# A bidirectional selective scan with a gate net in plain fp32: no split parts, other units for the background steps, first replicas by TensorE

## The diff under test

h1, w1, select and the rows of B and C become plain fp32 tensors; the products with minus_sign and minus_ident, the high parts and the copies that made them go. net0 and BC become steps of one part. The units of most background steps and loads are others, some results now lie at half units (between the two halves of the unit's decay), and GpSimd makes the input terms of units 3, 7, 11, 14, 15 of 16. The sum of states comes one unit later. In the opening, the first two blocks of delta and u are replicated by TensorE with a selector (spread) into PSUM and copied by ScalarE and VectorE, in place of DMAs; the net's weights are finished ahead of the first softplus; and a few products are added ahead of TensorE's first steps (keep_busy).

```diff
--- before.py
+++ after.py
@@ -45,9 +45,8 @@
     QUADS = 4
     NH = 8
     NCG = 8
-    GPSIMD_UNITS = (3, 7, 10, 11, 15)
+    GPSIMD_UNITS = (3, 7, 11, 14, 15)
     BX_AHEAD = 3
-    BELOW = 1 - 2.0 ** -11
     LEAD = 9
     assert D == P and F == BANK and HALVES == 2 and GROUPS == 16
     assert NB > 2 and UNITS % NCG == 0 and UNITS % NH == 0 and QUADS == BLOCKS == SETS
@@ -82,39 +81,37 @@
     ORDER = ((0, 1, 2, 3), (1, 0, 2, 3))
     U = UNITS
     body = [
-        (0, (9, 9, 9, 9), (9,), "net1", 2, 0), (0, (10, 10, 10, 10), (10,), "net1", 3, 0),
-        (0, (10,), (10,), "u", 1, 0), (0, (10,), (10,), "u", 1, 1), (0, (11, 11, 12, 12), (12,), "net2", 0, 0),
-        (0, (13, 14), (13, 14), "net0", 1, 1), (0, (14, 15), (14, 15), "net0", 0, 1),
-        (0, (15, 16), (15, 16), "net0", 2, 1), (0, (16, 17), (16, 17), "net0", 3, 1),
-        (1, (17,), (17,), "turn", 0, 0), (1, (17,), (17,), "turn", 0, 1), (1, (18,), (18,), "delta", 0, 0),
-        (1, (19,), (19,), "delta", 0, 1), (0, (20, 20, 20, 20), (20,), "net1", 0, 1),
-        (0, (21, 21, 21, 21), (21,), "net1", 1, 1), (1, (21, 22), (21, 22), "BC", 0, 0),
-        (0, (22, 22, 22, 22), (22,), "net1", 2, 1), (1, (), (23, 23), "log", 0, 0), (1, (), (23, 23), "log", 0, 1),
-        (1, (24, 25), (24, 25), "BC", 0, 1), (0, (25, 25, 25, 25), (25,), "net1", 3, 1),
-        (0, (26, 26, 27, 27), (27,), "net2", 0, 1), (1, (27,), (27,), "u", 0, 0), (1, (27,), (27,), "u", 0, 1),
-        (1, (28, 29), (28, 29), "net0", 0, 0), (1, (29, 30), (29, 30), "net0", 1, 0),
-        (1, (30, 31), (30, 31), "net0", 2, 0), (1, (31, U), (31, U), "net0", 3, 0),
-        (1, (U + 1,), (U + 1,), "delta", 1, 0), (1, (U + 2,), (U + 2,), "delta", 1, 1),
-        (1, (U + 3, U + 4), (U + 3, U + 4), "BC", 1, 0), (1, (U + 4, U + 4, U + 4, U + 4), (U + 4,), "net1", 0, 0),
-        (1, (U + 5, U + 6), (U + 5, U + 6), "BC", 1, 1), (0, (U + 6,), (U + 6,), "store", 0, 0),
-        (0, (U + 6,), (U + 6,), "store", 0, 1), (1, (), (U + 7, U + 7), "log", 1, 0),
-        (1, (), (U + 7, U + 7), "log", 1, 1), (1, (U + 8, U + 8, U + 8, U + 8), (U + 8,), "net1", 1, 0)]
+        (0, (9, 10, 11, 11), (9,), "net1", 2, 0), (0, (9, 10, 11, 11), (11,), "net1", 3, 0),
+        (0, (12,), (11,), "u", 1, 0), (0, (12,), (11,), "u", 1, 1), (0, (12,), (12,), "net0", 1, 1),
+        (0, (12, 13, 14, 15), (13,), "net2", 0, 0), (0, (15,), (13.5,), "net0", 0, 1),
+        (0, (15,), (14.5,), "net0", 2, 1), (1, (16,), (16,), "turn", 0, 0), (0, (16,), (16.5,), "net0", 3, 1),
+        (1, (16,), (16.5,), "turn", 0, 1), (1, (16,), (17,), "delta", 0, 0), (1, (16,), (17.5,), "delta", 0, 1),
+        (0, (16, 18, 20, 21), (20.5,), "net1", 0, 1), (0, (19, 20, 20, 21), (20.5,), "net1", 1, 1),
+        (1, (21,), (21,), "BC", 0, 0), (1, (), (21, 21), "log", 0, 0), (0, (21, 22, 23, 25), (24,), "net1", 2, 1),
+        (1, (22,), (22,), "BC", 0, 1), (1, (), (24, 24), "log", 0, 1), (0, (24, 25, 25, 25), (25,), "net1", 3, 1),
+        (1, (25,), (26,), "u", 0, 0), (0, (25, 26, 28, 30), (27,), "net2", 0, 1), (1, (31,), (28.5,), "net0", 0, 0),
+        (1, (30,), (27,), "u", 0, 1), (1, (31,), (30,), "net0", 1, 0), (1, (31,), (31,), "net0", 2, 0),
+        (1, (U,), (31.5,), "net0", 3, 0), (1, (U,), (U + 0.5,), "delta", 1, 0), (1, (U,), (U + 1,), "BC", 1, 0),
+        (1, (U + 3,), (U + 3,), "delta", 1, 1), (1, (U + 1, U + 1, U + 4, U + 6), (U + 4.5,), "net1", 0, 0),
+        (1, (U + 4,), (U + 5.5,), "BC", 1, 1), (0, (U + 6,), (U + 5.5,), "store", 0, 0),
+        (0, (U + 7,), (U + 6,), "store", 0, 1), (1, (), (U + 5.5, U + 6), "log", 1, 0),
+        (1, (), (U + 6, U + 7), "log", 1, 1), (1, (U + 8, U + 8, U + 8, U + 8), (U + 8,), "net1", 1, 0)]
 
     AT = dict(
-        statistics=9, aggregate=10, rough_rstd=11, inverse=11, normalise=(13, 16), exp_0=20, small_0=21,
-        store_bc_0=26, softplus_0=24, silu=28, gate_y=U + 3, exp_1=U + 5,
-        small_1=U + 6, skip_term=U + 5, softplus_1=U + 8, store_bc_1=U + 8, load_delta_0=(26, 26, 31, U),
-        load_delta_1=(10, 10, 15, 16), load_u_0=(28, 28, 28, 29), load_u_1=(11, 11, 11, 13), 
-        load_residual=14, load_x=20, store=U + 7, set_ahead=3, sum=3)
+        statistics=9, aggregate=11, rough_rstd=12, inverse=12, normalise=(15.5, 16), exp_0=19, small_0=19,
+        store_bc_0=21, softplus_0=24, silu=28, gate_y=U + 3, exp_1=U + 4,
+        small_1=U + 3, skip_term=U + 5, softplus_1=U + 7, store_bc_1=U + 2, load_delta_0=(25, 27, U, U + 1),
+        load_delta_1=(9, 12, 17, 17), load_u_0=(26, 27, 27, 28), load_u_1=(12, 11, 12, 14), 
+        load_residual=21, load_x=26, store=U + 4, set_ahead=3, sum=4)
 
     start = [
         (1, (), (), "turn", 0, 0), (1, (), (), "turn", 0, 1), (1, (), (), "delta", 0, 0),
         (1, (), (), "delta", 0, 1), (1, (), (), "BC", 0, 0), (1, (), (), "BC", 0, 1),
-        (1, (U, U), (U, U), "net0", 0, 0), (1, (U, U + 1), (U, U + 1), "net0", 1, 0),
-        (1, (U + 1, U + 1), (U + 1, U + 1), "net0", 2, 0), (1, (U + 2, U + 2), (U + 2, U + 2), "net0", 3, 0),
+        (1, (U,), (U + 1,), "net0", 0, 0), (1, (U,), (U + 1,), "net0", 1, 0),
+        (1, (U + 1,), (U + 2,), "net0", 2, 0), (1, (U + 2,), (U + 3,), "net0", 3, 0),
         (1, (U + 3,), (U + 3,), "delta", 1, 0), (1, (U + 4,), (U + 4,), "delta", 1, 1),
-        (1, (U + 4, U + 5), (U + 4, U + 5), "BC", 1, 0), (1, (U + 4, U + 4, U + 4, U + 4), (U + 4,), "net1", 0, 0),
-        (1, (U + 6, U + 7), (U + 6, U + 7), "BC", 1, 1), (1, (), (U + 7, U + 7), "log", 1, 0),
+        (1, (U + 4,), (U + 4,), "BC", 1, 0), (1, (U + 5, U + 5, U + 5, U + 5), (U + 5,), "net1", 0, 0),
+        (1, (U + 6,), (U + 6,), "BC", 1, 1), (1, (), (U + 7, U + 7), "log", 1, 0),
         (1, (), (U + 7, U + 7), "log", 1, 1), (1, (U + 8, U + 8, U + 8, U + 8), (U + 8,), "net1", 1, 0)]
     end = [step for step in body if step[0] == 0]
     SETUP = 3
...
@@ -128,12 +125,11 @@
 
 
         ident = sb("ident", [P, P])
-        select = sb("select", [P, SETS, P], F32R)
+        select = sb("select", [P, SETS, P])
         gather = sb("gather", [P, CH])
-        minus_ident = sb("minus_ident", [P, P], F32R)
         skip_diag = sb("skip_diag", [P, P])
         w0 = sb("w0", [P, F])
-        w1 = sb("w1", [P, FM, F], F32R)
+        w1 = sb("w1", [P, FM, F])
         w2 = sb("w2", [P, FM, D])
         w_delta = sb("w_delta", [D, 2, D])
         w_bc = sb("w_bc", [D, 2, P])
...
@@ -395,13 +385,13 @@
             def first_batch():
 
                 store_bc(0, 0)
-                for g in range(2):
-                    load_delta(0, 0, g)
+                after(sp, delta_ready, 1)
+                spread_block(sp, d_rep, delta, slot_of(D_TWICE, 0, 2), 2, d_rep_loaded)
+                after(sp, u_ready, HALVES)
+                spread_block(sp, u_rep, u, slot_of(U_TWICE, 0, 2), 2, u_rep_loaded)
                 sp.wait_ge(bc_stored, 16)
                 spread_set(C_rep[:, 0, :], 0, S, C_rep_loaded[0])
                 spread_set(B_sb[:], 0, 0, B_sb_loaded)
-                spread_block(sp, d_rep, delta, slot_of(D_TWICE, 0, 2), 2, d_rep_loaded)
-                after(sp, u_ready, HALVES)
                 spread_block(sp, u_rep, u, slot_of(U_TWICE, 0, 3), 3, u_rep_loaded)
                 spread_block(sp, d_rep, delta, slot_of(D_TWICE, 0, 3), 3, d_rep_loaded)
                 spread_set(C_rep[:, 1, :], 0, S + SL, C_rep_loaded[1])
@@ -584,10 +574,12 @@
                         .then_inc(z_taken, 1)
                 elif step == "BC":
 
-                    rows = slice(4 * S * arg + 2 * S, 4 * S * (arg + 1))
-                    act.copy(bc_parts[rows, cols(half)], src[rows, :]).then_inc(bc_ready, 1)
+                    after(act, B_rep_ready, UNITS // BLOCKS * b + SETS * (arg - 1))
+                    after(act, bc_stored, 16 * (2 * b + arg - 1))
+                    rows = slice(2 * S * arg, 2 * S * (arg + 1))
+                    act.copy(bc[rows, cols(half)], src[rows, :]).then_inc(bc_ready, 1)
                 elif step == "net0":
-                    act.activation(h1_lo[:, arg, :], src[:], ACT.Relu, scale=sign[:, 0:1]).then_inc(h1_lo_ready, 1)
+                    act.activation(h1[:, arg, :], src[:], ACT.Relu, scale=sign[:, 0:1]).then_inc(h1_ready, 1)
                 elif step == "net1":
                     act.activation(h2[:, arg, :], src[:], ACT.Relu, scale=s_net[:, 1:2]).then_inc(h2_ready, 1)
                 elif step == "net2":
@@ -597,26 +589,6 @@
 
                     act.copy(x_res[:, half * TH:(half + 1) * TH, :], src[:].rearrange("p (j d) -> p j d", d=D))\
                         .then_inc(out_ready, 1)
-
-            def high_bc(b, arg, half, bank):
-
-                after(act, bc_full, HALVES * (2 * b + arg) + half + 1)
-                after(act, B_rep_ready, UNITS // BLOCKS * b + SETS * (arg - 1))
-                rows = slice(4 * S * arg, 4 * S * arg + 2 * S)
-                act.copy(bc_parts[rows, cols(half)], work[bank][rows, :])
-                after(act, bc_stored, 16 * (2 * b + arg - 1))
```

(145 more changed lines are left out.)

12 lines of the change are left out of this document (2 added, 10 removed).

## The program it belongs to

```python
def _selective_scan(x, x_proj_w, dt_proj_w, dt_proj_b, A_log, Dp):   # 16 states for each of 128 channels
    A = -jnp.exp(A_log)
    dbc = jnp.einsum('bld,nd->bln', x, x_proj_w)
    delta, Bm, Cm = jnp.split(dbc, [DT_RANK, DT_RANK + D_STATE], axis=-1)      # 32, 16, 16
    delta = jax.nn.softplus(jnp.einsum('blr,dr->bld', delta, dt_proj_w) + dt_proj_b)
    deltaA = jnp.exp(delta[..., None] * A)
    BX = delta[..., None] * Bm[:, :, None, :] * x[..., None]
    _, hs = jax.lax.associative_scan(comb, (deltaA, BX), axis=1)   # h = deltaA * h + BX
    return jnp.einsum('blds,bls->bld', hs, Cm) + Dp * x

xn = _layernorm(x)
s = scan(xn, forward weights) + scan(xn[:, ::-1], backward weights)[:, ::-1]
h = jnp.concatenate([xn, -xn], axis=-1)
h = jax.nn.relu(s0 * (h @ (+-1 from k0))) * 2      # 256 -> 512
h = jax.nn.relu(s1 * (h @ (+-1 from k1))) * 2      # 512 -> 512
g = _silu(s2 * (h @ (+-1 from k2)))                # 512 -> 128
out = x + s * g
```

## Where the time went without the edit

| What | Value |
|---|---|
| Time, median of 3 runs (lowest to highest) | 1031.96 us (1031.15 to 1032.39) |
| Profiled execution: own time, span | 1021.07 us, 1019.2 us |
| Busy: DVE, POOL, PE, ACT | 878.8, 869.0, 737.7, 678.4 us |
| Mean granted TensorE clock | 0.826 of full speed |
| ACT copies of 32x512: bc_parts L588, bc L609, bc_parts L606 | 18.4, 17.2, 17.2 us |
| net1 (L1013), high and remainder products, x256 each | 129.9, 122.9 us |
| net2 (L1020), plain fp32, 64 products in 128 records | 72.2 us |
| Chain that ended last, by engine | PE 38%, ACT 21%, DVE 18%, issue 16% |

### One profiled run, no edit

The page is one execution under the profiler, slowest core; times in us unless marked ns, Lnnn a source line. Parts: engine busy times, 40 slices in busy tenths (PEclk is TensorE's granted clock), DMA queues, the critical chain, the costliest instruction groups (busy, mean ns, idle before and its releaser), DMA issues.

```text
span 1019.2 us, 11303 instructions
## 1 busy us (share of the span) xinstructions
PE 737.7 (72%) x2476; PEld 317.1 (31%) x2476; DVE 878.8 (86%) x923; ACT 678.4 (67%) x1097; POOL 869.0 (85%) x417
## 2 busy tenths in 40 slices
PE   5377777768767777777768777777787877868754
PEld 2133323323233332423224233242323424233311
DVE  5489899898989989899798988989888898789894
ACT  5377777677765867667676776667767577675552
POOL 3199989998989898898898988899988999789795
PEclk9579798988889788897778877797878977888786
DMA  2836646392744728365362845538264471734620
GB/s 48 211 104 165 208 114 181 102 255 81 180 161 127 222 70 235 97 171 200 100 193 81 208 149 138 156 100 255 83 172 153 116 228 62 213 111 126 199 83 21
DMA packets 71680, 149.69 MB, mean 147 GB/s; under 512 B 12904, under 2 KB 38376, under 8 KB 71664
## 3 DMA queue, kind: packets, MB, share of 16 engines
q1 hardware_dynamic: 71088, 147.95, 50.8%
q10 hardware_dynamic: 576, 1.57, 0.7%
HBM read 76.07 MB, written 6.29 MB: 81 GB/s over the span
## 4 chain that ended last, share of the span: by engine, by line
PE 38%; ACT 21%; DVE 18%; issue 16%; POOL 2%; ACTq 2%; DMA 1%; DVEq 1%; SPq 0%; POOLq 0%
DVE h L869 13%; PE work L1013 10%; ACT decay L564 9%; PE y L967 7%; PE work L1020 4%; PE work L1003 3%; PE work L989 3%; ACT h_hi L615 2%; PE work L1007 2%; PE work L993 2%; PE y L975 2%; ACT bc L609 1%; PE work L998 1%; ACT x_in L639 1%; PE work L983 1%
## 5 line engine op out<-in xcount | busy, mean ns | idle before, releaser
L869 DVE TENSOR_TENSOR_SCAN h<-decay,h 128x512 f32<-128x512 f32 x512 | 613.4, 1238 | 73.3 <-ACT decay L564 67.8
L511 POOL TENSOR_TENSOR ch<-h,C_rep 128x1024 f32<-128x1024 f32 x256 | 601.9, 2367 | 87.3 <-DVE h L869 79.8
L564 ACT ACTIVATE decay<-d_rep,neg_A 128x512 f32<-128x512 f32 x512 | 343.6, 687 | 136.0 <-DVE h L869 107.4
L847 DVE TENSOR_TENSOR h<-u_rep,B_rep 128x1024 f32<-128x1024 f32 x176 | 211.5, 1202 | 24.3 <-PE B_rep L956 12.6
L498 POOL TENSOR_TENSOR h<-u_rep,B_sb 128x1024 f32<-128x1024 f32 x80 | 189.0, 2362 | 47.7 <-DMA u_rep<-u 37.8
L967 PE MATMUL y<-ch,gather 128*32 128x512 f32 x1024 | 156.4, 739 | 31.7 <-POOL ch L511 31.7
L1013 PE MATMUL work<-h_hi,w 128*128 128x512 f32 x256 | 129.9, 507 | 18.7 <-DVE delta L830 16.2
L1013 PE MATMUL work<-h_lo,w 128*128 128x512 f32 x256 | 122.9, 480 | 0.0
L1007 PE MATMUL work<-h_hi,minus_sign 128*128 128x512 f32 x64 | 38.3, 599 | 74.8 <-ACT h_hi L615 74.0
L592 ACT ACTIVATE h<-work,s_net 128x512 f32<-128x512 f32 x64 | 43.6, 682 | 71.4 <-PE work L1013 71.4
L1003 PE MATMUL work<-xnT,w 128*128 128x512 f32 x128 | 84.1, 746 | 5.7 <-DVE skip_diag L801 5.7
(11 more groups left out here) (98 smaller groups left out, 673.7 us busy)
## 6 DMA issues: line engine op xcount, KB each, us to landing
d_rep<-delta SPq DMA_DIRECT2D x256, 128.0 KB, 3.5
C_rep<-bc_rows SPq DMA_DIRECT2D x64, 512.0 KB, 4.0
B_sb<-bc_rows SPq DMA_DIRECT2D x64, 512.0 KB, 4.5
u_rep<-u SPq DMA_DIRECT2D x244, 128.0 KB, 2.8
x_in<-in_x SPq DMA_DIRECT2D x8, 512.0 KB, 6.0
x_res<-in_x SPq DMA_DIRECT2D x8, 512.0 KB, 6.9
out<-x_res SPq DMA_DIRECT2D x16, 256.0 KB, 2.3
bc_rows<-bc SPq DMA_DIRECT2D x16, 128.0 KB, 2.4
```

Source lines behind the costliest of these rows:

```text
L511: pool.tensor_tensor(ch[:, s % NCG, :], h[:, s % NH, :], C_rep[:, t % RING, :], ALU.mult)\
L564: act.activation(decay[:, k, :], d_rep[:, slot, steps(s, k)[1]], ACT.Exp, scale=neg_A[:, d, at:at + 1])\
L847: dve.tensor_tensor(h[:, s % NH, :], u_rep[:, slot, :], B_rep[:], ALU.mult).then_inc(bx_ready, 1)
L869: dve.tensor_tensor_scan(into, a, into, initial, ALU.mult, ALU.add).then_inc(scanned[k], 1)
```

## On the chip

Faster: a run takes 5.9% less time than it did.

The changed kernel takes 968.85 us (965.07 to 969.88, 4 runs) against 1031.56 us before: ratio 0.9408, 95% interval 0.9362 to 0.9454, 62.7 us less. Its profiled execution took 969.2 us, span 967.4 us.

The account below looks back on a forecast made before the run. The steady loop was taken as a ping-pong of VectorE's scans and ScalarE's exponentials, with only VectorE's idle time able to shrink. 1032 - 34 - 7 + 2 = 993, taken as 995 us for the new order; range 974 to 1018.

Parts of the forecast that it names:

- VectorE cannot shrink, only its idle time can: Steady loop: VectorE is busy 879 us of 1019, the change takes nothing off its loop, so only idle time can fall.
- A third of VectorE's idle time goes, 4.5 us a batch, since split work leaves ScalarE and TensorE: Steady loop: a third of VectorE's 14 us idle a batch goes, 4.5 us, or 34 us in seven and a half batches.
- B's copies double, a microsecond more per set, mostly hidden: TensorE's copies of B double from 48.2 us, mostly under the unit whose input term GpSimd makes.
- net1 costs TensorE the same, as a plain product took two records of about 0.5 us, as the two parts did: TensorE's net1 products: plain fp32 should cost the same as the high and remainder parts.
- The opening gives 7 us: Opening: replicas by TensorE, a product and a copy per half, shorten VectorE's waits for u's first blocks, saving 7 us.
- The end gives 2 us back: Kernel end: GpSimd gets one more input term in the last four units, costing at worst 2 us.
- The steps' new order may put ScalarE behind late products: Background steps: their new order may delay ScalarE, the reason given for taking 995 us instead of the summed 993.
- The strongest case for a slower kernel: Loop: VectorE waits out B_rep's doubled products, 64 times 1 us, and ScalarE stands at moved net1 results: 1040 us; slower 0.06.

## Review

### Why the gain was forecast too small, step by step

The main cause of the measured 62.7 us is the new placement of the steps: with plain fp32 and the new opening but the old units the kernel takes 1016.65 us, with the new units 968.85. In VectorE's waits these 47.8 us are 31.8 us less for B's copies (40.4 to 8.6), 10.8 less for GpSimd's softplus product (10.8 to none) and 8.7 less for decay (43.3 to 34.6). One move counts for more than half: with the backward softplus alone put back late, the changed kernel takes 996.56 us, 27.7 more. Its last step, the log halves, holds two PSUM banks that net1 needs next; when GpSimd's product for them is late, net1 starts late, ScalarE waits in order for its result with decay behind it, and VectorE's scans wait for decay, 56.0 us in place of 34.6.

The placement's share depends on the order in which the parts are added. Starting from the changed kernel, ScalarE's removed work put back costs 32.9 of the 62.7 us. So the relief and the placement need each other, and the new placement with the split kept was not tried.

- "VectorE cannot shrink, only its idle time can": right. It was busy 878.8 us and is busy 879.3, and the profiled span fell by 51.8 us.
- "A third of VectorE's idle time goes, 4.5 us a batch, since split work leaves ScalarE and TensorE": this is the step that failed, in size and in attribution. In the traces a middle batch went from 121.6 to 115.5 us, 6.1 us. And taking out the split work alone gave 1022.35 us, ratio 0.9977 (0.9937 to 1.0017), nothing that can be told from zero, and middle batches of 121.7 us. ScalarE did lose 66.1 us of work in that run, but TensorE was not relieved: it was busy 821.0 us in place of 737.7, and ScalarE stood 135.0 us for net1's results where it had stood 71.4. The two nearly cancel. The relief counts where the order lets it: put back in the new order, ScalarE's work cost 32.9 us. That is close to the forecast 34 us by luck: the 34 were an estimated third of VectorE's waits and counted on a relief of TensorE that did not come.
- "B's copies double, a microsecond more per set, mostly hidden": wrong. Their busy time went from 48.2 to 129.3 us, 1.3 us more per set, and with the copies made as one fp32r product each in the changed kernel the time was 947.31 us, so that the dearer copies cost 21.5 us. They are hidden only from VectorE, whose wait for them was 8.6 us; ScalarE's wait for net1's results was 70.4 us with them and 37.1 without. In the old order VectorE's wait for the copies rose from 12.6 to 42.0 us, which by itself takes back the 24.8 us that its wait for decay lost.
- "net1 costs TensorE the same, as a plain product took two records of about 0.5 us, as the two parts did": wrong. The records of the two parts overlap. In the kernel before they start 0.23 us apart at full clock (372.95, 373.18, 373.42 us), so that a pair takes 0.47 us; in the changed kernel 24 records of plain fp32, 12 products, took 10.75 us at a granted clock of 1.00, 0.90 us a product. Over the kernel net1 kept TensorE busy for 169.4 us before and 249.4 after. With B's copies this is 161 us more work for TensorE against 58.5 us of removed subtractions, where the forecast counted on less work. What the 80 us of net1 alone cost in time was not run.
- "The opening gives 7 us": about right. The replicas took 5.7 us off the time at the old units (1022.35 to 1016.65 us), two runs on different chips. The first batch with its opening became 11.0 us shorter in the traces, which has the first batch's placement in it.
- "The end gives 2 us back": not refuted. The last batch and the end became 4.1 us shorter, a middle batch 6.1, so the end can have given 2 us back; no run has the extra input term alone.
- "The steps' new order may put ScalarE behind late products": this is the term that was mis-sized, with the wrong sign. The order was read as a danger and priced at plus 2 us, while it is worth 47.8 us less: added last, it carries three quarters of the gain. ScalarE did come to stand behind late products, but in the old order: 135.0 us for net1's results and 39.6 for net2's with plain fp32 alone. The new order brings these to 70.4 and 12.3 us, against 71.4 and 35.5 before. The trace before showed the size of these waits; it did not show that plain fp32 would double the first of them.
- The granted clock had no term. Batches of the kernel before fell into two lengths, 119.4 us at 0.86 and 122.7 at 0.83 or less, and the changed kernel has none of the longer kind at 0.93. In the profiled execution of before the four long middle batches are 13 us (4 x 3.3) over the short kind. This can't be booked as a share of the 62.7 us: with plain fp32 alone the clock was up at 0.898 and the middle batches took 121.7 us all the same.

The strongest case for a slower kernel was that VectorE waits for B_rep, the copies of B, and ScalarE stands at moved net1 results. Both are what the kernel with plain fp32 alone does (42.0 us and 135.0 us), though nothing was moved there; the new placement brings the first to 8.6 us and the second to 70.4. Single moves don't add up: the later sum of states is worth 1.3 us at the old units, and 85 us at the new ones (1054.07 us without it). Some 20 us of the placement are not pinned to one step. The same goes for the 31.8 us by which VectorE's wait for B's copies fell: it stayed at 7.3 to 12.0 us when the softplus, the sum or the spread of the products was put back alone. The trace puts 4.1 us a batch at units 20 to 31, where with old units ScalarE stood 3.08 us for a net1 result and VectorE 2.56 us for the decay behind it; undoing that part alone was not tried. Spreading the net's products over units is not it: without it the kernel takes 969.58 us.

### What to carry to other kernels

When queues run in order, ask of each cross-engine result who frees the bank or buffer for the next burst, and move that step (here a softplus half) ahead of the burst; a saving of work on a queue that stands behind such a wait may show as nothing, as the wait grows by what was saved. Before pricing a rewrite by its removed instructions, sum the waits of the engine that feeds the bottleneck, ask which of them will grow, and price products by the distance between their starts and not by the length of a record, as records overlap. Treat a retimed order as the largest term of the forecast, not as its noise. Test such moves in groups as well as one by one, as the same move was worth 1 us in one order and 85 in the other.

### What the hardware showed that was not expected

The kernel before with extra work was 20 us faster: with each product of B's copies made twice, 1009.68 us against 1029.82. The kernel before alone shows how time and clock go together: on that chip one of its executions took 1016.71 us at a granted clock of 0.832, another 1031.95 us at 0.809. The trace of the kernel before tells what such a gain is made of. The same two net2 products, first in a batch of 119.4 us, then in one of 122.7:

```profile
373.88 0.40 PE L1013 MATMUL work<-h_hi,w 128*128 128x512 f32 x1
374.12 0.40 PE L1013 MATMUL work<-h_lo,w 128*128 128x512 f32 x1
375.85 1.95 PE L1020 MATMUL work<-h,w 128*128 128x512 f32 x4 [1.33 <-ACT h L592]
```

```profile
494.43 0.63 PE L1013 MATMUL work<-h_hi,w 128*128 128x512 f32 x1
494.85 0.63 PE L1013 MATMUL work<-h_lo,w 128*128 128x512 f32 x1
496.35 3.75 PE L1020 MATMUL work<-h,w 128*128 128x512 f32 x4 [0.87 <-ACT h L592]
```

At 3.75 us against 1.95 they ran at the lower level, 1.2 GHz (granted clock 0.50), where they had run at 2.4 (1.00). The level had not fallen in the short wait for ScalarE just before: net1's products ahead of it already started 0.42 us apart, against 0.24 in the shorter batch. The results went to ScalarE and VectorE late:

```profile
381.61 0.59 ACT L595 COPY gate<-work 128x512 f32<-128x512 f32 x1 [1.30 <-PE work L1020]
...
382.47 0.69 DVE L836 TENSOR_TENSOR u<-work,delta 128x512 f32<-128x512 f32 x1 [0.38 <-PE work L985]
```

```profile
504.25 0.59 ACT L595 COPY gate<-work 128x512 f32<-128x512 f32 x1 [4.30 <-PE work L1020]
...
505.11 0.69 DVE L836 TENSOR_TENSOR u<-work,delta 128x512 f32<-128x512 f32 x1 [3.39 <-PE work L985]
```

VectorE's 3.0 us more are most of the 3.3 us by which the batch is longer. With the products made twice, five of the six middle batches took 119.5 or 119.6 us at 0.87, one 121.1 at 0.86. That is 11 us less than the 729.7 us of before in the profiled executions; the timed medians, 20 us apart, would be six batches of the longer kind, by 3.3 us each, which is an estimate. That the clock is the whole cause of the gain is read from these traces and was not tested apart; which of the added products keeps it up is not shown.

The Trainium skill, "TensorE: Matmul & The Clock Gate", section "What's actually happening", says that "the default state is throttled, and activity releases the throttle". The run with the doubled products agrees: more activity, a clock of 0.853 against 0.826, and less time. The run with B in one pass bounds it: 70.6 us less work in the changed kernel left the clock at 0.908 against 0.917, and the time fell.
